# Rotary queries of attention A: sine products out of PSUM, the swap of halves after them

**Profiler page.** One profiled execution on the slowest core, in us unless ns is written; L12 is line 12 of the kernel. 1 busy time (PEld: TensorE's weight loads), 2 busy tenths in 40 slices (PEclk: granted clock), 3 DMA queues, 4 the chain that ended last, 5 costly groups with the idle time before them and its releaser, 6 DMA issues. The chain is left out here.

```text
span 1533.5 us, 26670 instructions
## 1 busy us (share of the span) xinstructions
PE 1463.5 (95%) x8904; PEld 1262.6 (82%) x8904; DVE 1171.0 (76%) x2661; ACT 835.8 (55%) x2040; POOL 612.6 (40%) x484
## 2 busy tenths in 40 slices
PE   8899999998799999988999999999999879999998
PEld 6677777776688888877899999989999868888887
DVE  7889999999765555587888888888888777555554
ACT  4788888885432333326766666666666433333322
POOL 2577777875100000017766666666666210000000
PEclk9899999999999999998999999999999999999999
DMA  2265555555210000003222222213222200010001
GB/s 101 53 161 142 154 145 151 148 129 149 82 41 22 22 21 0 1 1 91 62 70 61 71 63 64 75 42 80 73 50 49 56 22 21 21 42 21 0 0 56
DMA packets 73155, 100.16 MB, mean 65 GB/s; under 512 B 10304, under 2 KB 63552, under 8 KB 73024
## 3 DMA queue, kind: packets, MB, share of 16 engines
q1 hardware_dynamic: 73024, 98.55, 24.3%
HBM read 37.56 MB, written 2.23 MB: 26 GB/s over the span
## 5 line engine op out<-in xcount | busy, mean ns | idle before, releaser
L1834 DVE TENSOR_TENSOR f_hidden<-ps,f_silu 128x512 f32<-128x512 f32 x128 | 87.6, 689 | 201.7 <-PE ps L122 201.6
L481 POOL TENSOR_TENSOR ab_swapped<-ab_swapped,const 128x512 f32<-128x512 f32 x126 | 162.9, 1293 | 167.6 <-ACT ab_swapped L476 167.6
L1725 ACT ACTIVATE f_silu<-ps 128x512 f32<-128x512 f32 x128 | 76.3, 598 | 276.8 <-PE ps L122 276.8
L120 PE MATMUL ps<-xh,f_wl 128*128 128x512 f32 x512 | 203.2, 397 | 1.6 <-DVE f_hidden L1834 1.6
L121 PE MATMUL ps<-xl,f_wh 128*128 128x512 f32 x512 | 202.8, 396 | 0.0
L122 PE MATMUL ps<-xh,f_wh 128*128 128x512 f32 x512 | 202.5, 396 | 0.0
L1536 POOL TENSOR_TENSOR ab_qk<-ab_qk,ab_swapped 128x512 f32<-128x512 f32 x126 | 172.5, 1369 | 9.9
L1304 ACT ACTIVATE ab_probs<-ab_probs,ab_negmax 128x128 f32<-128x128 f32 (+1 forms) x256 | 114.6, 448 | 82.6 <-DVE ab_negmax L1407 80.6
L73 POOL TENSOR_TENSOR rstd<-shifted,minus_half 128x4 f32<-128x4 f32 x16 | 16.2, 1013 | 339.6 <-DVE shifted L67 339.6
L771 ACT ACTIVATE aa_probs<-ps,aa_negmax 128x256 f32<-128x256 f32 x256 | 119.2, 471 | 47.1 <-DVE aa_negmax L846 44.0
L120 PE MATMUL ps<-f_wh,f_hl 128*128 128x256 f32 x512 | 144.2, 282 | 0.4 <-DVE x L1850 0.4
(11 more groups left out here) (210 smaller groups left out, 4377.5 us busy)
## 6 DMA issues: line engine op xcount, KB each, us to landing
ab_probsT<-ab_squares SPq DMA_DIRECT2D x128, 192.0 KB, 3.6
aa_probsT<-f_stages SPq DMA_DIRECT2D x128, 128.0 KB, 2.6
b_stages<-keys SPq DMA_DIRECT2D x128, 128.0 KB, 2.7
f_stages<-wf_in SPq DMA_DIRECT2D x16, 768.0 KB, 4.5
aa_spread<-aa_inv_line SPq DMA_DIRECT2D x64, 128.0 KB, 3.0
b_stages<-wb_qkv_in SPq DMA_DIRECT2D x8, 768.0 KB, 6.3
a_stage<-wa_in SPq DMA_DIRECT2D x8, 608.0 KB, 4.3
x<-x_in SPq DMA_DIRECT2D x4, 512.0 KB, 7.0
```

Source lines behind the costliest of these rows:

```text
L120: nc.tensor.matmul(out, ll, rh, start=start, stop=False)
L481: return engine.tensor_tensor(by_batch(out), by_batch(src), table(c, rows, col), ALU.mult)
L1834: nc.vector.tensor_tensor(hidden[:, m, :], UP(m), silu[:, m, :], ALU.mult).then_inc(hid_done, 1)
```

**Timings so far.**

| | of the profiled execution |
|---|---|
| its time, its span | 1535.29 us, 1533.5 us |
| TensorE busy | 1463.5 us, 95% |
| VectorE busy | 1171.0 us, 76% |
| ScalarE busy | 835.8 us, 55% |
| GpSimd busy | 612.6 us, 40% |
| from 200 to 300 us (attention A): TensorE, VectorE, ScalarE, GpSimd | 95.06, 92.88, 81.97, 77.76 us |
| granted clock of TensorE, 200 to 300 us | 1.00 |

**Reference program.**

```python
def apply_rope(x):
    xf = x.astype(jnp.float32).reshape(*x.shape[:-1], D // 2, 2)
    x0, x1 = (xf[..., 0], xf[..., 1])
    out = jnp.stack([x0 * cos - x1 * sin, x1 * cos + x0 * sin], axis=-1)
    return out.reshape(x.shape).astype(x.dtype)
...
q = x @ q_a_w.T @ q_b_w.T
q = q.reshape(B, S, H, QK_D).transpose(0, 2, 1, 3)
q_pass, q_rot = (q[..., :NOPE_D], q[..., NOPE_D:])
...
q_rot = apply_rope(q_rot.transpose(0, 2, 1, 3)).transpose(0, 2, 1, 3)
...
scores = jnp.einsum('bhqd,bhkd->bhqk', query, key) * SCALING
attn = jax.nn.softmax(scores.astype(jnp.float32), axis=-1).astype(query.dtype)
```

**Change tried.** VectorE now makes both products of a query tile out of PSUM, the cosines over all rows and the sines over rows 64 to 127, unswapped, the latter written into rows 0 to 63 of the buffer. ScalarE then copies the two halves of the sine product crosswise from there into rows 64 to 127, and GpSimd subtracts. The signal that frees the PSUM bank comes after the second product, and TensorE waits for it alone. The sine products in SBUF of both engines are gone. This holds for slots 1 and later; slot 0 is prepared in an earlier stage that stays as it was.

```diff
@@ attention_a, TensorE: project
                 after(pe, rope_read, free)
-                after(pe, swap_done, free)
@@ ScalarE: swap
-                swap_a(nc, first_bank(n, h), swapped_of(n, h)).then_inc(swap_done, 1)
+                turned = swapped_of(n, h)
+                nc.scalar.copy(turned[64:96], turned[32:64])
+                nc.scalar.copy(turned[96:128], turned[0:32]).then_inc(swap_done, 1)
@@ VectorE: rope
-                times_table(nc.vector, c, raw_of(n, h), first_bank(n, h), ALL_ROWS, C_COSA).then_inc(rope_read, 1)
-
-            def sines(n, h):
-                dve.wait_ge(swap_done, 2 * n + h + 1)
-                rows = swapped_of(n, h)[64:128]
-                times_table(nc.vector, c, rows, rows, ROT_ROWS, C_SINA).then_inc(sin_done, 1)
+                times_table(nc.vector, c, raw_of(n, h), first_bank(n, h), ALL_ROWS, C_COSA)
+                after(dve, swap_done, 0 if n == 1 else h + 1 if n == 2 else m - 1)
+                times_table(nc.vector, c, swapped_of(n, h)[0:64], first_bank(n, h)[64:128], ROT_ROWS, C_SINA).then_inc(rope_read, 1)
@@ VectorE: step
-                if j == 2 and n + 3 < SLOTS:
-                    sines(n + 3, 1)
@@ VectorE: before the loop
-            sines(1, 0)
...
-            sines(1, 1)
...
-            sines(2, 0)
...
-            sines(2, 1)
@@ GpSimd: rotate
-                if n < 3:
-
-                    pool.wait_ge(sin_done, 2 * n + h + 1)
-                elif h == 1:
-
-                    pool.wait_ge(sin_done, n + 4)
-                else:
-
-                    pool.wait_ge(swap_done, 2 * n + h + 1)
-                    times_table(nc.gpsimd, c, other, other, ROT_ROWS, C_SINA).then_inc(side_done, 1)
-                    pool.wait_ge(side_done, n - 2)
+                pool.wait_ge(swap_done, 2 * n + h + 1)
                 pool.wait_ge(rope_read, 2 * n + h + 1)
-                nc.gpsimd.tensor_tensor(rows, rows, other, ALU.add).then_inc(rotated, 1)
+                nc.gpsimd.tensor_tensor(rows, rows, other, ALU.subtract).then_inc(rotated, 1)
```

More of the change, by code:

```diff
@@ L539, in attention_a @@
         wo_ready, wo_hi, wo_lo = a.wo_ready, a.wo_hi, a.wo_lo
-        proj_ready, rope_read, swap_done, sin_done, side_done = a.proj_ready, a.rope_read, a.swap_done, a.sin_done, sem("side_done")
+        proj_ready, rope_read, swap_done = a.proj_ready, a.rope_read, a.swap_done
         rotated, q_hi, q_lo = a.rotated, a.q_hi, a.q_lo
```

**Estimate beforehand.** VectorE was taken to bound attention A: 0.18 us more per slot, 5.2 us over 29 slots, less 2.6 us at fold waits and 0.5 us at the start, gives 2.1 us, so 1536 us (no change), between 1528 and 1543 us.

**Outcome.** The edit cost 0.73% of the run time.

The kernel takes 1546.12 us after the change (median of 5 runs, 1545.52 to 1547.93) against 1534.76 us before (1531.46 to 1538.02): the ratio is 1.0073, with a 95% interval from 1.0059 to 1.0088. It is slower by 11.4 us. The span of the profiled execution grew from 1533.5 to 1544.3 us.

What follows compares the result with a forecast made beforehand.

Steps and rivals of the forecast that it cites:

- what bounds the stage: Attention A, 130 to 330 us: VectorE's work per slot, about one slot in 10 us, sets the time.
- GpSimd's freed time: Attention A: GpSimd loses one sine product per slot, worth nothing by itself.
- the price of a sine product: VectorE, each slot: a product out of PSUM lasts 0.68 us, next starts after 0.60; two cost 1.20 us.
- what the old product cost: VectorE, each slot: the lost sine product from SBUF, 983 ns on average, charged about 1.02 us.
- the waits at the folds: VectorE waiting for ScalarE in some 13 slots: about 0.2 us of each filled, 2.6 us back.
- The start of the stage: Attention A's start, a chain through the engines: shorter by about 0.5 us.
- idle time: ScalarE: copies from SBUF may be a little longer, but idle time absorbs this; no us charged.
- The strongest way to the slow side: PSUM products cost 0.68 us, no fold wait filled: 0.38 us a slot, 11 us, 1545 us; over 0.3% slower: chance 0.3.

**Why the prediction was wrong.**

The prediction was no change, 1536 us, within 1528 to 1543 us. The kernel took 1546.12 us, slower by 11.4 us.

**The main cause is VectorE's work.** Attention A works in 32 slots of about 10 us, and VectorE bounds them. The change gives it 0.616 us more work in each, where the prediction had 0.18: 14.8 us over the 24 slots in the middle of the stage, of which 6.5 us are hidden in waits that VectorE had anyway, those for ScalarE in the slots where weights are folded. In the slots without a fold nothing hides it: they took 9.61 us on average before and 9.95 us after. With the same instructions in the same order, but the sine products on rows 0 to 63, the work per slot fell from 10.178 to 9.602 us and the kernel took 1530.91 us, where the kernel before took 1535.45 us beside it. With the sine product of one of a slot's two heads left out it took 1520.72 us.

**Right: what bounds the stage.** The prediction held that VectorE goes from one instruction to the next but for its waits at the weight folds, and that GpSimd's freed time is worth nothing. GpSimd's busy time fell by 38 us, and the kernel became slower. With one sine product less on VectorE, every slot became 0.88 us shorter, the whole of what the product had taken.

**The step that failed: the price of a sine product.** The prediction charged two products with the step of a cosine product, 0.60 us from its start to the next, 1.20 us in all; one of them, left out, was worth 0.88 us. The price was there to be read: the old product, on the same rows 64 to 127, had a step of 0.72 us in the trace of the kernel before, and the prediction took the cosine product's 0.60 for the new ones all the same. In a row of instructions on all 128 rows a step is 0.57 to 0.63 us, although each lasts 0.65 to 0.70: the next starts before the last ends. A sine product on rows 64 to 127 starts only when the instruction ahead has ended, and the next starts only when it has ended. The step ahead grows from 0.59 to 0.68 us, its own from 0.60 to 0.72, and with the maximum directly behind it the maximum's from 0.60 to 0.72. Five instructions of a slot are held in this way, 0.12 us each (0.576 us between the two kernels, divided by 5). It is the first row read and not the number of rows: with 64 rows from row 0, and with 128 rows, every such step was 0.60 again, while products from SBUF on rows 64 to 127 took 0.68 and 0.72 like those from PSUM.

The Trainium skill has this as a model (VectorE: DVE Perf Modes, section Two Vector instructions with no wait between them): "A held instruction starts only when every earlier Vector instruction has finished", and held is one whose input or output starts in another group of 32 rows than the last one in the same memory. By that rule the trace agrees even in the odd one: the maximum reads only PSUM, so the transposition behind it is the first to read SBUF again from row 0, and it starts 0.72 us behind the maximum; an add that reads both memories behind the product leaves the next at 0.61.

**Mis-sized: what the old product cost.** It was charged 1.02 us. It started on row 64 too, so it held two instructions, and where GpSimd was in its add it lasted longer: 1.44 us in the slot below, where it ends 0.56 us after GpSimd's add. So did all sixteen products of the stage that began during such an add, 1.05 to 1.44 us long and ended 0.55 or 0.56 us behind it; the others lasted 0.69. Its step was 1.01 us on average, and the one ahead of it was longer by 0.1 us: about 1.12 us. The rows are from the timelines of GpSimd and VectorE of the kernel before:

```profile
195.98 1.28 POOL L963 TENSOR_TENSOR a_raw<-a_raw,a_swapped 64x512 f32<-64x512 f32 x1
...
196.38 1.44 DVE L481 TENSOR_TENSOR a_swapped<-a_swapped,const 64x512 f32<-64x512 f32 x1
```

The Trainium skill (SBUF — State Buffer, section SBUF: two separate sides) says that a VectorE instruction with two SBUF inputs and a GpSimd instruction that reads SBUF exclude each other for their whole length; this hold-up agrees, and with one input from PSUM all 59 products from 60 to 410 us lasted 0.692 to 0.694 us. The change did remove about 0.29 us of hold-ups per slot: the old product lasted 0.98 us on average there, 0.69 without them.

**Mis-sized, the other way: the waits at the folds.** The prediction let about 0.2 us of each be filled, 2.6 us in all. They shrank from 1.16 to 0.62 us each on average, 12 of them in the 24 slots, which gave back 6.5 us there. In the whole stage they went from 15.4 to 9.6 us, as one of 1.25 us is new at its start, so 5.8 us came back. The forecast was saved from a larger miss by this. One such wait in the kernel before, 0.84 us in the same place after:

```profile
226.71 0.49 DVE L825 TENSOR_TENSOR a_wl<-ps,a_wh 128x128 fp32r<-128x128 f32 x2 [1.38 <-ACT a_wh L440]
```

The start of the stage, forecast to be shorter by 0.5 us, was not: the first reciprocal (VectorE makes one in each slot) came at 69.3 us in both kernels, and three slots later the changed one was 1.0 us behind.

**Missed altogether: the swap starts later.** The swap is ScalarE's crosswise copy of the two rotary halves. The prediction gave ScalarE idle time and so no price to the order and to the copies. But the swap now waits for both products, and ScalarE's fold copies stand behind the swap, and VectorE behind those. From the start of the second head's first product to the first fold instruction it took 3.23 us before and 3.52 us after, at each wait for the folded query weights. Of the 0.29 us, 0.21 are the later start of the swap (1.39 us after the product's start, in place of 1.18) and 0.08 its two copies, which last 0.62 us each from SBUF in place of 0.58 from PSUM. VectorE's own work in that stretch grew by 0.83 us, from 1.85 to 2.68, so its wait shrank by 0.54 and not by 0.83. For 13 such waits that makes an estimate of 4 us of the loss.

An early swap can give back more than that. With the sine product first and the swap right behind it, the swap started 0.66 us earlier than in the changed kernel and 0.45 us earlier than in the kernel before; the gaps were 0.25 us at the folds of the query weights and none at those of the output weights, and the kernel took 1536.38 us, the same as before (ratio 1.0001). With only the swap made to wait for the cosine product as well, it took 1547.76 us. The late swap did not make waits that the kernel before lacked: it keeps VectorE from hiding the rest of its added work in them. Either mend alone, another first row (which computes something else) or a swap earlier than in both kernels, takes the loss away.

The strongest way to the slow side, 1545 us, was named, and its number is near the measured one: 0.38 us a slot against 0.346. That is luck. Its condition, 0.68 us a product and no fold wait filled, did not hold: the products cost more and the waits gave back more. Its sum also took the old product at 0.98 us; with the 1.02 us charged elsewhere it would be 0.34 us a slot.

**What to carry to other kernels.**

Price an instruction on a saturated engine by the starts around it, the one ahead and the two behind, and take them from an instruction with the same first row, not from one with the same length. A product on rows 64 to 127 between instructions that start at row 0 cost about 0.2 to 0.3 us beyond the usual step of 0.60 us here. When two products are joined, make first the one that another engine waits for, and give it its own signal: that alone was worth 10 us here, more than the later swap had cost, as the wait at each fold then held more of VectorE's work.

**What the runs showed of the hardware.**

- VectorE overlapped instructions by 0.06 to 0.1 us where their operands start at row 0, and did not where one of them starts at row 64 (steps of 0.60 and 0.72 us). The number of rows, 64 or 128, made no difference to the step or the length (0.67 and 0.68 us).
- The instruction behind the next one can be held as well: the transposition two places behind a sine product started 0.72 us after the maximum. Where a cosine product or an add stood behind the sine product instead, the one after it followed in 0.61 us.
- ScalarE's copy of 32 x 512 took 617 ns from SBUF and 577 ns from PSUM. Two of a slot's four copies stand ahead of the fold: from the start of the swap to VectorE's first instruction on the folded query weights it was 2.13 us with them and 2.05 us with those from PSUM.
